# Token mixing between two long passes: its weights loaded in the attention pass, the norm beside the token product, the values multiplied by the output weights beside the softmax

## The chip, the core and the metric

The kernel runs on one core of a Trainium2 chip. TensorE (PE) multiplies matrices; its weight loads are listed apart as PEld. VectorE (DVE) and ScalarE (ACT) work elementwise and read what PE has written, GpSimd (POOL) works elementwise in on-chip memory and issues the indirect DMAs, SyncE (SP) issues the plain ones. The metric is the device time of one execution in microseconds (us): a median of three runs, beside one more execution that the hardware profiler recorded.

## What is computed

A graph convolution with normalisation over 50000 nodes of 256 features, then an attention over slices. This is the second half, where the change lies:

```python
x = x + _L0_gnn_ref(_layernorm(x, axis=-1), W1, b1, W2, b2, edge_index)
...
fx_mid = (x @ W_fx + b_fx).reshape(B, N, H, D).transpose(0, 2, 1, 3)
x_mid = (x @ W_x + b_x).reshape(B, N, H, D).transpose(0, 2, 1, 3)
slice_weights = jax.nn.softmax((x_mid @ W_slice + b_slice) / temp, axis=-1)
slice_norm = slice_weights.sum(axis=2)
slice_token = jnp.einsum('bhnc,bhng->bhgc', fx_mid, slice_weights)
slice_token = slice_token / (slice_norm[..., None] + 1e-05)
q = slice_token @ W_q
k = slice_token @ W_k
v = slice_token @ W_v
attn = jax.nn.softmax(jnp.einsum('bhgc,bhkc->bhgk', q, k) * SCALE, axis=-1)
out_slice = jnp.einsum('bhgk,bhkc->bhgc', attn, v)
out_x = jnp.einsum('bhgc,bhng->bhnc', out_slice, slice_weights)
return out_x.transpose(0, 2, 1, 3).reshape(B, N, INNER) @ W_out + b_out
```

There are 8 heads of 64 columns and 64 slices each, so 512 slice columns in all. The softmax over slices is taken for each node; the attention itself is between 64 slices, once per head, and so small.

## The kernel before

The nodes, padded to 50176, are worked on in 392 tiles of 128 rows, four tiles to a group; groups go round a ring of four buffers. Each stage is one block: within it the engines run their own programs and meet at semaphores, and at its end all engines wait for each other. The stages are, in order: the judging of the edges with some constants (`judge_edges`), the degrees, a first transform, the first convolution (`first_conv`), the attention pass (`second_conv`), the mixing (`mix_tokens`), and the writing (`write_output`).

The **attention pass** gathers rows by indirect DMA (`gather`, on POOL), collects them on PE (`collect`, L1613 and L1615), makes the rows `x1`, the logits and the slice weights of each tile, and stores both: `x1` (L1343) and `slice_weights` (L1347). PE adds each tile's slice weights times the normalised rows `y` into two accumulators (`add_tokens`, L1649). Column 255 of `y` holds ones, so one row of these sums is the norm of each slice. At the pass's end DVE copies the accumulators to `token_sums` (L1597). The accumulated rows are centred, so a last column of `W_fx` is taken away from the others (L1782) and the bias takes its place as a row (L1717).

The **mixing** is one chain. PE spreads the norm row over all partitions with a mask, `pick_last`, that POOL builds (L1730). DVE adds a small number (`m_safe`), takes the reciprocal (`m_inv`) and scales `token_sums` into `mean_t` (L1779). SP meanwhile loads all weights of the mixing. PE multiplies by `w_fx` (L1737), the token product; then come queries and keys (L1741, L1742), values (L1744), scores (L1748), a softmax of one pass over all heads (L1789 to L1798), the transposes of the probabilities (L1752), probabilities times values (L1756), and the product with the output weights (L1761, L1762), whose two-head form needs `out_t`, a zeroed buffer with heads in alternating halves. The result is `mixed`, 512 by 256. Matrix products of plain 32-bit floats are two instructions each.

The **writing** reads `slice_weights` and `x1` back, a group at a time and three groups ahead, turns each tile (L1882), splits it in a high part by ACT (`o_hi`, L1894) and a rest by DVE (`o_lo`, L1924), multiplies by the split `mixed` (L1869, L1870, L1873), adds `x1` and the bias, and stores. `mixed` is split at its opening (L1908, L1910), and its first three groups are loaded there.

Two rules of the code matter for the order. An engine takes its instructions strictly as written, so whatever stands behind a waiting instruction waits too. And SP's loads are issued in the order of its program, each taking SP some tenths of a microsecond.

Of the kernel before, what the change touches and what calls it, by code (L numbers as in the profile page):

```python
# [5 lines left out]
F32 = mybir.dt.float32  # L6
# [4 lines left out]
ALU = mybir.AluOpType  # L11
# [141 lines left out]
def judge_edges(nc, m):  # L153
# [3 lines left out]
    with ExitStack() as ctx:  # L157
# [33 lines left out]
        def _(pool):  # L191
# [19 lines left out]
            pool.wait_ge(consts, 14)  # L211
# [8 lines left out]
            pool.wait_ge(selected, 2 + m.chunks)  # L220
# [1060 lines left out]
def second_conv(nc, m, near):  # L1281
# [6 lines left out]
    with ExitStack() as ctx:  # L1288
# [44 lines left out]
        def _(sp):  # L1333
# [14 lines left out]
            for g in range(RING):  # L1348
                load(g, g)
            loop(sp, m, group)  # L1350
            for b in range(2):
                sp.wait_ge(x1_stored[b], 8 * m.ng)
# [100 lines left out]
        def _(dve):  # L1453
# [140 lines left out]
            make_inverse(m.nt - 1, 1)  # L1594
            dve.wait_ge(tokens_ok, last_tile + 1)
# [85 lines left out]
def mix_tokens(nc, m):  # L1681


    with ExitStack() as ctx:
        sb = lambda n, s, d=F32: ctx.enter_context(nc.sbuf_tensor(n, s, d))
        sem = lambda n: ctx.enter_context(nc.semaphore(n))
        ps = lambda n, s: ctx.enter_context(nc.psum_tensor(n, s, F32))
        w_fx, fx_last = sb("w_fx", [P, KD, HEADS * HD]), sb("fx_last", [P, HEADS * HD])
        pick_last = sb("pick_last", [P, P])
        w_q, w_k, w_v = sb("w_q", [HD, HD]), sb("w_k", [HD, HD]), sb("w_v", [HD, HD])  # L1690
        w_out = sb("w_out", [HD, HEADS, D])
        safe, inv = sb("m_safe", [P, HS]), sb("m_inv", [P, HS])
        mean_t = sb("mean_t", [P, KD, HS])
        token_t = sb("token_t", [HD, HS])
        q_t, k_t, v = sb("q_t", [HD, HS]), sb("k_t", [HD, HS]), sb("v", [SL, HS])
        top, total, inv_total = sb("m_top", [SL, HEADS]), sb("m_total", [SL, HEADS]), sb("m_inv_total", [SL, HEADS])
        shifted, expd, probs, probs_t = (sb(n, [SL, HS]) for n in ("m_shifted", "m_expd", "probs", "probs_t"))

        out_t = sb("out_t", [HD, HEADS, P])
        bank = [ps(f"mix{i}", [P, HS]) for i in range(4)]  # L1700
        inputs_in, zero_ok, step, made = sem("m_inputs_in"), sem("m_zero_ok"), sem("m_step"), sem("m_made")
        exp_ok, lessened, bias_in = sem("m_exp_ok"), sem("m_lessened"), sem("m_bias_in")
        picked = sem("m_picked")
# [5 lines left out]
        @block.sync  # L1709
        def _(sp):  # L1710
            sp.dma_start(w_fx[:, :, :], m.w_fx_dram.rearrange("(k p) n -> p k n", p=P)).then_inc(inputs_in, 16)
            sp.dma_start(fx_last[:, :], m.w_fx_dram[D - 1:D, :].partition_broadcast(P)).then_inc(inputs_in, 16)
            for to, of in ((w_q, m.w_q_dram), (w_k, m.w_k_dram), (w_v, m.w_v_dram)):
                sp.dma_start(to[:, :], of).then_inc(inputs_in, 16)
            sp.dma_start(w_out[:, :, :], m.w_out_dram.rearrange("(h c) n -> c h n", c=HD)).then_inc(inputs_in, 16)
            sp.wait_ge(lessened, 2)
            sp.dma_start(w_fx[P - 1:P, KD - 1, :], m.b_fx_dram).then_inc(bias_in, 16)  # L1717

        @block.gpsimd
        def _(pool):  # L1720
            pool.memset(pick_last[:, :], 0.0).then_inc(picked, 1)
            pool.wait_ge(picked, 1)
            pool.affine_select(out=pick_last[:, :], in_=pick_last[:, :], compare_op=ALU.not_equal, fill=1.0,
                               base=-(P - 1), pattern=[[0, P]], channel_multiplier=1).then_inc(picked, 1)
            pool.memset(out_t[:, :, :], 0.0).then_inc(zero_ok, 1)

        @block.tensor
        def _(pe):
            pe.wait_ge(picked, 2)
            pe.matmul(bank[2][:, :], pick_last[:, :], m.token_sums[:, KD - 1, :], start=True, stop=True  # L1730
                      ).then_inc(made, 1)
            pe.wait_ge(inputs_in, 96)
            pe.wait_ge(bias_in, 16)
            pe.wait_ge(step, 4)
# [8 lines left out]
            for h in range(HEADS):  # L1743
                done = pe.matmul(bank[2][0:SL, head(h)], token_t[:, head(h)], w_v[:, :], start=True, stop=True)  # L1744
# [291 lines left out]
```

## Time and profile before

| | |
|---|---|
| median of three runs | 3911.0 us (3909.0 to 3913.46) |
| the profiled execution | 3918.12 us |
| its span, first to last instruction | 3916.5 us |
| PE busy | 3724.4 us (95%) |
| DVE, ACT, POOL busy | 3313.8, 2233.5, 2394.1 us |
| granted clock of PE, mean over the span | 0.981 of 2.4 GHz |
| attention pass, from its first load | 1477.55 us |
| mixing, from SP's first load | 3125.56 us |
| writing, from its first turned tile | 3175.26 us |

Times of the trace count from the span's start. The profiled execution took 1.6 us more than its span, and 7.1 us more than the median run. An engine's share of busy time is an average over all stages; what a change in one stage is worth has to be read in that stage. In the rows further down, a bracket at a row's end gives the idle time of that engine before the row and what ended it.

### The profile page before, as it was taken

To read this page: it belongs to the slowest core of one execution; us is meant where nothing else is said; L and a number is where in the kernel's file an instruction comes from. 1 tells how busy PE (TensorE), PEld (TensorE's weight loads), DVE (VectorE), ACT (ScalarE), POOL (GpSimd) and SP (SyncE) were. 2 spreads that over 40 slices of the span, in tenths; PEclk is the share of its full clock that TensorE was granted. 3 is DMA by queue.
4 is the path that set the end of the run, shared out by engine and by line. 5 is a ranking of instruction groups with operands and counts; after the bars stand their busy time and mean duration, and the time that the engine had idled before them with its cause. 6 is when DMAs were issued, how large, how long until landed. Compare 5 with 4: busy or idle time off the path is not lost. (4 is left out here: it accounts for less than half of the span.)

```text
span 3916.5 us, 101845 instructions
## 1 busy us (share of the span) xinstructions
PE 3724.4 (95%) x21733; PEld 3064.1 (78%) x21734; DVE 3313.8 (85%) x9229; ACT 2233.5 (57%) x7648; POOL 2394.1 (61%) x3169
## 2 busy tenths in 40 slices
PE   3899979999999996999999999999999879999999
PEld 2899968888888884666666666666666579999999
DVE  8999969999999987999999999999999645555555
ACT  0577746666666674666666666666666413333332
POOL 0677767788778766666666666666666323333333
PEclk9999989999999997999999999999999979999999
DMA  1788868888888874444444444444444357777886
GB/s 27 232 263 263 264 205 277 270 279 275 270 275 273 275 240 147 160 164 156 161 155 164 159 161 161 161 161 161 160 161 162 116 192 281 278 278 280 281 280 232
DMA packets 436679, 828.60 MB, mean 212 GB/s; under 512 B 32131, under 2 KB 335491, under 8 KB 411396
## 3 DMA queue, kind: packets, MB, share of 16 engines
q1 hardware_dynamic: 398852, 723.88, 54.5%
q0 software_dynamic: 37632, 102.81, 8.9%
q14 instruction: 156, 1.28, 0.1%
q8 instruction: 39, 0.64, 0.1%
HBM read 465.85 MB, written 360.71 MB: 211 GB/s over the span
## 5 line engine op out<-in xcount | busy, mean ns | idle before, releaser
L1649 PE MATMUL tokens_n<-weights_n,y 128*128 128x512 f32 x1564 | 735.3, 593 | 0.0
L1903 POOL TENSOR_TENSOR o_base<-o_x,b_out 128x256 f32<-128x256 f32 x392 | 276.6, 734 | 497.4 <-DVE o_out L1918 448.7
L1079 PE MATMUL agg_n<-got_n,hot_n 128*128 x2352 | 542.9, 381 | 26.9 <-DMA got_n<-messages,src_now_n 23.1
L1894 ACT ACTIVATE o_hi<-o_turned 128x512 fp32r<-128x512 f32 x392 | 234.4, 598 | 522.5 <-PE o_turned L1882 522.5
L1431 POOL TENSOR_TENSOR weights_n<-expd_n,inv_total_n 128x512 f32<-128x512 f32 x392 | 456.4, 1164 | 117.3 <-DVE inv_total_n L1526 117.3
L1079 PEld LDWEIGHTS agg_n<-got_n,hot_n 128*128 128x128 f32 x2352 | 448.3, 191 | 90.9 <-issue 29.9
L1924 DVE TENSOR_TENSOR o_lo<-o_turned,o_hi 128x512 fp32r<-128x512 f32 x392 | 271.7, 693 | 266.3 <-ACT o_hi L1894 266.3
L1613 PE MATMUL agg_n<-got_hi_n,hot_n 128*128 x1176 | 454.0, 416 | 34.5 <-DVE got_n L1508 34.5
L1392 ACT ACTIVATE expd_n<-logits_n,neg_top_n 128x64 f32<-128x64 f32 x1568 | 463.7, 307 | 0.0
L971 POOL DMA_INDIRECT got_n<-messages,src_now_n x392 | 408.5, 1042 | 85.6 <-issue 56.5
L1414 POOL DMA_INDIRECT got_n<-messages,src_now_n x392 | 404.0, 1031 | 90.5 <-issue 59.3
L1373 ACT ACTIVATE y<-x_n,mean_shift_n,rstd_n 128x255 f32<-128x255 f32 x392 | 235.1, 600 | 364.2 <-DVE mean_shift_n L1501 347.4
L1421 POOL TENSOR_TENSOR rstd_n<-var_n,half 128x1 f32<-128x1 f32 x392 | 221.3, 565 | 354.5 <-DVE var_n L1494 353.8
L1869 PE MATMUL o_product<-mixed_hi,o_hi 128*128 128x256 f32 x1568 | 424.9, 304 | 0.0
L978 POOL TENSOR_TENSOR base_n<-base_n,b 128x256 f32<-128x256 f32 x392 | 335.1, 856 | 141.2 <-ACT base_n L1015 136.8
L1649 PEld LDWEIGHTS tokens_n<-weights_n,y 128*128 128x128 f32 x1564 | 266.5, 190 | 188.0 <-issue 187.6
L1870 PE MATMUL o_product<-mixed_lo,o_hi 128*128 128x256 f32 x1568 | 393.0, 283 | 0.0
L1101 PE MATMUL product_n<-w_n,cent_t_n 128*128 128x256 f32 x1568 | 370.6, 379 | 0.0
L688 POOL TENSOR_TENSOR t_cent<-t_rows,t_mean_var 128x256 f32<-128x256 f32 x392 | 232.3, 621 | 200.5 <-DVE t_mean_var L623 200.5
L1613 PEld LDWEIGHTS agg_n<-got_hi_n,hot_n 128*128 128x128 f32 x1176 | 224.6, 191 | 128.0 <-issue 127.9
L1633 PE MATMUL logits_n<-logit_hi,y_hi_n 128*128 128x512 f32 x784 | 315.7, 403 | 0.9 <-ACT expd_n L1392 0.8
L1392 ACT ACTIVATION_READ_ACCUMULATOR expd_n<-logits_n,neg_top_n 128x1 f32 x1568 | 316.0, 202 | 0.0
(197 smaller groups left out, 10213.0 us busy)
## 6 DMA issues: line engine op xcount, KB each, us to landing
slice_weights<-weights_n SPq DMA_DIRECT2D x98, 1024.0 KB, 4.0
o_weights<-slice_weights SPq DMA_DIRECT2D x98, 1024.0 KB, 6.1
t_rows<-in_x SPq DMA_DIRECT2D x98, 512.0 KB, 4.5
messages<-t_out SPq DMA_DIRECT2D x98, 512.0 KB, 3.2
own_n<-messages SPq DMA_DIRECT2D x98, 512.0 KB, 5.8
base_n<-in_x SPq DMA_DIRECT2D x98, 512.0 KB, 4.7
messages<-out_n SPq DMA_DIRECT2D x98, 512.0 KB, 3.2
z<-base_n SPq DMA_DIRECT2D x98, 512.0 KB, 3.5
```

Source lines behind the costliest of these rows:

```text
L971: pool.indirect_dma_start(out=got[:, k, :], out_offset=None, in_=own_rows, in_offset=bass.IndirectOffsetOnAxis(ap=src_now[:, b, j:j + 1], ...
L978: pool.tensor_tensor(base[:, b, j, :], base[:, b, j, :], m.b2[:, :], ALU.add).then_inc(base_ok, 1)
L1079: done = pe.matmul(agg[:, j, :], hot[:, b * SLOTS + j, n, :], got[:, bass.ds(k, 1), :].rearrange("p a d -> p (a d)"), start=n == 0, stop=n ...
L1101: done = pe.matmul(product[:, k, i, :], cent_t[:, k, i, c, :], w[:, c, :], start=c == 0, stop=c == KD - 1)
L1392: done = act.activation(expd[:, j % 2, h * SL:(h + 1) * SL], logits[j % 2][:, h * SL:(h + 1) * SL], ACT.Exp, bias=neg_top[:, j % 2, h:h + ...
L1414: pool.indirect_dma_start(out=got[:, k, :], out_offset=None, in_=m.messages[1], in_offset=bass.IndirectOffsetOnAxis(ap=src_now[:, b, j:j + ...
L1431: pool.tensor_tensor(heads(weights[:, b, j, :]), heads(expd[:, j % 2, :]), per_head(inv_total[:, j % 2, :]), ALU.mult).then_inc(weights_ok, 1)
L1613: pe.matmul(agg[:, j % 2, 0:D], hot[:, (b % 2) * SLOTS + j, n, :], got_hi[:, bass.ds(k, 1), :].rearrange("p a d -> p (a d)"), start=n == 0 ...
L1633: pe.matmul(logits[par][:, :], y_hi[:, par, c, :], m.w_hi[:, c, :], start=c == 0, stop=False)
L1649: done = pe.matmul(tokens[c][:, :], m.y[0:rows, b % 2, j, c * P:(c + 1) * P], weights[0:rows, b, j, :], start=at == 0, stop=at == last_tile)
L1869: pe.matmul(product[par][:, :], hi[:, par, c, :], mixed_hi[:, c, :], start=c == 0, stop=False)
L1870: pe.matmul(product[par][:, :], hi[:, par, c, :], mixed_lo[:, c, :], start=False, stop=False)
```

## The change

Five things are changed together.

1. The weights of the mixing are loaded at the start of the attention pass, behind its first four group loads; they stay in on-chip memory of their own for the whole kernel. The column of `W_fx` is taken away at the end of the pass, and the bias row loaded behind the pass's last store. `pick_last` is built among the constants at the kernel's start.
2. The token product takes `token_sums` as they are. The norm's reciprocal is made on 64 partitions and multiplied in when the product is read, so `mean_t` goes.
3. ACT copies the keys; the values are one product of the same kind as queries and keys, transposed (`v_t`).
4. The values of each head are multiplied by that head's output weights (`mix_value`, copied by ACT to `value`) after the scores and ahead of the transposes; the probabilities go straight into the zeroed two-head buffer, now `probs_t`, and the last product is probabilities times `value`. The product of probabilities and values goes.
5. The result is split into its high part and rest as it is read, half by half (`mixed_hi` by ACT, `mixed_lo` by DVE). The first three groups of the writing are loaded at the start of the mixing.

```diff
@@ second_conv, sync @@
             for g in range(RING):
                 load(g, g)
+            sp.dma_start(m.w_fx[:, :, :], m.w_fx_dram.rearrange("(k p) n -> p k n", p=P)).then_inc(m.mix_in, 16)
+            sp.dma_start(m.fx_last[:, :], m.w_fx_dram[D - 1:D, :].partition_broadcast(P)).then_inc(m.mix_in, 16)
...
+            sp.dma_start(m.w_out[:, :, :], m.w_out_dram.rearrange("(h c) n -> c h n", c=HD)).then_inc(m.mix_in, 16)
             loop(sp, m, group)
+            sp.wait_ge(m.fx_lessened, KD)
+            sp.dma_start(m.w_fx[P - 1:P, KD - 1, :], m.b_fx_dram).then_inc(m.fx_bias_in, 16)
@@ second_conv, vector @@
             make_inverse(m.nt - 1, 1)
+            dve.wait_ge(m.mix_in, 96)
+            for k in range(KD):
+                dve.tensor_tensor(m.w_fx[:, k, :], m.w_fx[:, k, :], m.fx_last[:, :], ALU.subtract
+                                  ).then_inc(m.fx_lessened, 1)
             dve.wait_ge(tokens_ok, last_tile + 1)
@@ mix_tokens, sync @@
+            for g in range(RING - 1):
+                sp.dma_start(m.out_weights[:, g, :, :], one_group(weights_dram, g, HS)).then_inc(m.out_rows_in[g], 16)
+                sp.dma_start(m.out_x1[:, g, :, :], one_group(x1_dram, g, D)).then_inc(m.out_rows_in[g], 16)
@@ mix_tokens, tensor @@
-                    done = pe.matmul(bank[3][0:HD, head(h)], w_fx[:, k, head(h)], mean_t[:, k, head(h)],
+                    done = pe.matmul(bank[3][0:HD, head(h)], m.w_fx[:, k, head(h)], m.token_sums[:, k, head(h)],
...
+            pe.matmul(bank[2][0:HD, :], m.w_v[:, :], token_t[:, :], start=True, stop=True).then_inc(v_made, 1)
...
+            pe.wait_ge(v_ok, 1)
+            for h in range(HEADS):
+                done = pe.matmul(value_bank[h // 2][0:SL, h % 2, :], v_t[:, head(h)], m.w_out[:, h, :],
+                                 start=True, stop=True)
+                if h % 2 == 1:
+                    done.then_inc(value_made, 1)
+            pe.wait_ge(probs_ok, 1)
             for h in range(HEADS):
                 done = pe.transpose(bank[0][0:SL, head(h)], probs[:, head(h)], m.ident[0:SL, 0:SL])
...
+            pe.wait_ge(turned_ok, 2)
+            pe.wait_ge(value_ok, HEADS // 2)
@@ mix_tokens, scalar @@
+            act.wait_ge(k_made, 1)
+            act.activation(k_t[:, :], bank[1][0:HD, :], ACT.Copy).then_inc(k_ok, 1)
+            act.wait_ge(shifted_ok, 1)
             act.activation(expd[:, :], shifted[:, :], ACT.Exp, scale=float(HD) ** -0.5).then_inc(exp_ok, 1)
+            for n in range(HEADS // 2):
+                act.wait_ge(value_made, n + 1)
+                act.activation(value[:, 2 * n:2 * n + 2, :], value_bank[n][0:SL, :, :], ACT.Copy).then_inc(value_ok, 1)
+            for n in range(2):
+                act.wait_ge(mixed_made, n + 1)
+                act.activation(m.mixed_hi[:, 2 * n:2 * n + 2, :], bank[2 + n][:, :].rearrange("p (c n) -> p c n", c=2),
+                               ACT.Copy).then_inc(hi_ok, 1)
@@ mix_tokens, vector @@
+            dve.tensor_tensor(token_t[:, :], bank[3][0:HD, :], inv[:, :], ALU.mult).then_inc(token_ok, 1)
...
+                dve.tensor_tensor(m.mixed_lo[:, 2 * n:2 * n + 2, :], bank[2 + n][:, :].rearrange("p (c n) -> p c n", c=2),
+                                  m.mixed_hi[:, 2 * n:2 * n + 2, :].bitcast(F32), ALU.subtract).then_inc(lo_ok, 1)
@@ write_output @@
-            for g in range(RING - 1):
-                load(g, g)
...
-            pe.wait_ge(split, 2)
```

On PE, the whole of the mixing. Before, up to the first step of the last product (out is left of the arrow; `mix` are the result banks in PSUM):

```order
L1730 MATMUL mix<-token_sums,pick_last 128x512
L1737 MATMUL mix<-mean_t,w_fx 64x64 x16
L1741 MATMUL mix<-token_t,w_q 64x512
L1742 MATMUL mix<-token_t,w_k 64x512
L1744 MATMUL mix<-w_v,token_t 64x64 x8
L1748 MATMUL mix<-k_t,q_t 64x64 x8
L1752 MATMUL mix<-ident,probs 64x64 x8
L1756 MATMUL mix<-probs_t,v 64x64 x8
L1761 MATMUL mix<-w_out,out_t 128x256
```

and of the change:

```order
L1738 MATMUL mix<-token_sums,pick_last 128x512
L1744 MATMUL mix<-token_sums,w_fx 64x64 x16
L1748 MATMUL mix<-token_t,w_q 64x512
L1749 MATMUL mix<-token_t,w_k 64x512
L1750 MATMUL mix<-token_t,w_v 64x512
L1754 MATMUL mix<-k_t,q_t 64x64 x8
L1758 MATMUL mix_value<-w_out,v_t 64x256 x8
L1764 MATMUL mix<-ident,probs 64x64 x8
L1770 MATMUL mix<-value,probs_t 128x256
```

The token product no longer reads `mean_t`, eight products with the output weights now stand between the scores and the transposes, and the product of probabilities and values is gone; the last product keeps its size and its eight steps.

On DVE, from the pass's last reciprocal to the copy of the values. Before:

```order
L1526 RECIPROCAL inv_total_f<-total_f 128x8
L1597 COPY token_sums<-tokens_f 128x512 x2
L1288 UNCONDITIONAL_BRANCH
L1989 UNCONDITIONAL_BRANCH
L1771 UNCONDITIONAL_BRANCH
L1774 TENSOR_SCALAR m_safe<-mix 128x512
L1776 RECIPROCAL m_inv<-m_safe 128x512
L1779 TENSOR_TENSOR mean_t<-token_sums,m_inv 128x512 x2
L1782 TENSOR_TENSOR w_fx<-w_fx,fx_last 128x512 x2
L1784 COPY token_t<-mix 64x512
L1787 COPY q_t<-mix 64x512
L1787 COPY k_t<-mix 64x512
```

and of the change:

```order
L1537 RECIPROCAL inv_total_f<-total_f 128x8
L1608 TENSOR_TENSOR w_fx<-w_fx,fx_last 128x512 x2
L1612 COPY token_sums<-tokens_f 128x512 x2
L1291 UNCONDITIONAL_BRANCH
L1997 UNCONDITIONAL_BRANCH
L1790 UNCONDITIONAL_BRANCH
L1793 TENSOR_SCALAR m_safe<-mix 64x512
L1795 RECIPROCAL m_inv<-m_safe 64x512
L1798 TENSOR_TENSOR token_t<-mix,m_inv 64x512
L1800 COPY q_t<-mix 64x512
L1802 COPY v_t<-mix 64x512
```

The two subtractions have moved ahead of `token_sums` into the pass, the two scalings are gone, and the norm's multiplication has taken the place of the copy to `token_t`. (These rows are from the copy of the pass for edges far apart; the one that runs has the same order.)

On SP, the loads of the mixing and the first one of the writing. Before:

```order
L1711 DMA w_fx<-in_w_fx_dram 128x2x512
L1712 DMA fx_last<-in_w_fx_dram 128x512
L1714 DMA w_q<-in_w_q_dram 64x64
L1714 DMA w_k<-in_w_k_dram 64x64
L1714 DMA w_v<-in_w_v_dram 64x64
L1715 DMA w_out<-in_w_out_dram 64x8x256
L1717 DMA w_fx<-in_b_fx_dram 1x512
L1684 UNCONDITIONAL_BRANCH
L1839 UNCONDITIONAL_BRANCH
L1844 DMA o_weights<-slice_weights 128x2048
```

and of the change, from the pass's last store on:

```order
L1350 DMA slice_weights<-weights_f 128x2048
L1361 DMA w_fx<-in_b_fx_dram 1x512
L1291 UNCONDITIONAL_BRANCH
L1997 UNCONDITIONAL_BRANCH
L1725 UNCONDITIONAL_BRANCH
L1729 DMA o_weights<-slice_weights 128x2048
L1730 DMA o_x<-x 128x1024
```

The six weight loads have left this place for the start of the pass, the bias row stands behind the last store, and the writing's first loads are the only ones of the mixing.

## Rows read from the trace of the kernel before

**Rows 1.** Pass, mixing, writing: busy of PE, PEld, DVE, ACT, POOL; clock; DMA; GB/s.

```profile
1500.00:3112.58 1612.58, 1596.61 (x7040) 1087.16 (x7040) 1479.99 (x4775) 1083.73 (x4692) 1065.58 (x1163) 1.00 0.45 157
...
3125.56:3175.26 49.70, 23.28 (x111) 16.24 (x111) 16.75 (x22) 0.63 (x1) 1.45 (x4) 0.50 0.22 69
3175.26:3916.50 741.24, 737.36 (x6272) 736.92 (x6272) 433.78 (x784) 234.36 (x392) 276.59 (x392) 1.00 0.78 275
```

**Rows 2.** Instructions of the mixing in order of time: start, duration, engine, line.

```profile
3125.90 0.20 POOL L1721 MEMSET pick_last<- 128x128 f32 x1 [13.65 <-issue]
...
3126.62 2.08 PE L1730 MATMUL mix<-token_sums,pick_last 128*128 128x512 f32 x2 [14.04 <-POOL pick_last L1723]
...
3129.46 3.35 DVE L1776 RECIPROCAL m_inv<-m_safe 128x512 f32<-128x512 f32 x1
...
3134.86 1.29 DVE L1782 TENSOR_TENSOR w_fx<-w_fx,fx_last 128x512 f32<-128x512 f32 x2 [0.72 <-DMA w_out<-in_w_out_dram]
...
3137.66 3.64 PE L1737 MATMUL mix<-mean_t,w_fx 128*64 128x64 f32 x32 [8.97 <-DMA w_fx<-in_b_fx_dram]
...
3142.08 1.96 PE L1741 MATMUL mix<-token_t,w_q 64*64 64x512 f32 x2 [0.78 <-DVE token_t L1784]
...
3143.84 1.91 PE L1742 MATMUL mix<-token_t,w_k 64*64 64x512 f32 x2
...
3149.43 1.96 PE L1748 MATMUL mix<-k_t,q_t 64*64 64x64 f32 x16 [1.97 <-DVE v L1787]
...
3154.47 0.68 DVE L1798 TENSOR_TENSOR probs<-m_expd,m_inv_total 64x512 f32<-64x512 f32 x1
...
3155.20 1.06 PE L1752 MATMUL mix<-ident,probs 64*64 64x64 f32 x8 [3.81 <-DVE probs L1798]
...
3159.04 0.75 DVE L1807 COPY out_t<-mix 64x256 f32<-64x256 f32 x2 [2.06 <-PE mix L1756]
...
3159.84 1.22 PE L1761 MATMUL mix<-w_out,out_t 64*128 64x256 f32 x2 [0.84 <-DVE out_t L1807]
...
3167.07 1.29 DVE L1810 COPY mixed<-mix 128x512 f32<-128x512 f32 x2 [7.29 <-PE mix L1762]
3168.85 0.35 SPq L1844 DMA_DIRECT2D o_weights<-slice_weights  x1
...
3175.26 1.94 PE L1882 MATMUL o_turned<-ident,o_weights 128*128 128x128 f32 x8 [8.22 <-DMA o_x<-x]
```

**Rows 3.** The page's groups of instructions: busy, mean ns of one, idle before.

```profile
L1894 ACT ACTIVATE o_hi<-o_turned 128x512 fp32r<-128x512 f32 x392 | 234.4, 598 | 522.5 <-PE o_turned L1882 522.5
L1431 POOL TENSOR_TENSOR weights_n<-expd_n,inv_total_n 128x512 f32<-128x512 f32 x392 | 456.4, 1164 | 117.3 <-DVE inv_total_n L1526 117.3
...
L1924 DVE TENSOR_TENSOR o_lo<-o_turned,o_hi 128x512 fp32r<-128x512 f32 x392 | 271.7, 693 | 266.3 <-ACT o_hi L1894 266.3
```

**Rows 4.** Start of the attention pass: POOL's seventh gather and PE's first product.

```profile
1489.28 0.95 POOL L1414 DMA_INDIRECT got_n<-messages,src_now_n  x1 [0.30 <-issue]
...
1493.15 0.57 PE L1613 MATMUL agg_n<-got_hi_n,hot_n 128*128 x1 [25.76 <-DVE got_n L1508]
```

**Rows 5.** Start of the first convolution: the same two.

```profile
521.64 0.95 POOL L971 DMA_INDIRECT got_n<-messages,src_now_n  x1 [0.30 <-issue]
...
526.41 4.21 PE L1079 MATMUL agg_n<-got_n,hot_n 128*128 x9 [23.15 <-DMA got_n<-messages,src_now_n]
```

**Rows 6.** End of the attention pass on POOL and DVE.

```profile
3111.21 1.04 POOL L1431 TENSOR_TENSOR weights_n<-expd_n,inv_total_n 128x512 f32<-128x512 f32 x1 [1.17 <-DVE inv_total_n L1526]
...
3112.61 1.29 DVE L1597 COPY token_sums<-tokens_n 128x512 f32<-128x512 f32 x2 [1.48 <-PE tokens_n L1649]
```

**Rows 7.** Start of the kernel: POOL's selections and DVE's reduction.

```profile
6.73 2.99 POOL L218 TENSOR_SCALAR_AFFINE_SELECT below<-below 128x392 f32<-128x392 f32 x4
...
11.37 0.56 DVE L251 TENSOR_REDUCE any_bad<-apart 128x1 f32<-128x392 f32 x1
```

**Rows 8.** A stretch of the writing's opening, columns as in rows 1.

```profile
3180.00:3182.00 2.00, 2.00 (x14) 2.00 (x13) 0.94 (x2) 0.60 (x1) 1.74 (x3) 0.70 1.02 412
```

More of the change, by code:

```diff
@@ L1699, in mix_tokens @@
-        out_t = sb("out_t", [HD, HEADS, P])
+        shifted, expd, probs = (sb(n, [SL, HS]) for n in ("m_shifted", "m_expd", "probs"))
+        probs_t, value = sb("probs_t", [SL, HEADS, P]), sb("value", [SL, HEADS, D])
         bank = [ps(f"mix{i}", [P, HS]) for i in range(4)]
-        inputs_in, zero_ok, step, made = sem("m_inputs_in"), sem("m_zero_ok"), sem("m_step"), sem("m_made")
-        exp_ok, lessened, bias_in = sem("m_exp_ok"), sem("m_lessened"), sem("m_bias_in")
-        picked = sem("m_picked")
+        value_bank = [ps(f"mix_value{i}", [P, 2, D]) for i in range(4)]
@@ L1710, in _ @@
         def _(sp):
[L1711 to L1715, printed above, removed]
@@ L1722, in _ @@
[L1722 to L1725, printed above, removed]
+            pool.memset(probs_t[:, :, :], 0.0).then_inc(zero_ok, 1)
         @block.tensor
         def _(pe):
-            pe.wait_ge(picked, 2)
-            pe.matmul(bank[2][:, :], pick_last[:, :], m.token_sums[:, KD - 1, :], start=True, stop=True
-                      ).then_inc(made, 1)
@@ L1738, in _ @@
                                      start=k == 0, stop=k == KD - 1)
-            done.then_inc(made, 1)
-            pe.wait_ge(step, 5)
-            pe.matmul(bank[0][0:HD, :], w_q[:, :], token_t[:, :], start=True, stop=True)
-            pe.matmul(bank[1][0:HD, :], w_k[:, :], token_t[:, :], start=True, stop=True)
-            for h in range(HEADS):
-                done = pe.matmul(bank[2][0:SL, head(h)], token_t[:, head(h)], w_v[:, :], start=True, stop=True)
-            done.then_inc(made, 1)
@@ L1777, in _ @@
-            dve.wait_ge(step, 2)
-            for k in range(KD):
-                dve.tensor_tensor(mean_t[:, k, :], m.token_sums[:, k, :], inv[:, :], ALU.mult).then_inc(step, 1)
-            dve.wait_ge(inputs_in, 96)
-            for k in range(KD):
-                dve.tensor_tensor(w_fx[:, k, :], w_fx[:, k, :], fx_last[:, :], ALU.subtract).then_inc(lessened, 1)
-            dve.wait_ge(made, 2)
-            dve.tensor_copy(token_t[:, :], bank[3][0:HD, :]).then_inc(step, 1)
-            dve.wait_ge(made, 3)
@@ L1786, in _ @@
-            for n, to in enumerate((q_t, k_t, v)):
-                dve.tensor_copy(to[:, :], bank[n][0:HD, :]).then_inc(step, 1)
-            dve.wait_ge(made, 4)
-            dve.tensor_reduce(top[:, :], heads(bank[3][0:SL, :]), AX.X, ALU.max).then_inc(step, 1)
-            dve.wait_ge(step, 9)
+            dve.wait_ge(norm_made, 1)
+            dve.tensor_scalar(safe[:, :], bank[2][0:HD, :], TOKEN_EPS, None, ALU.add).then_inc(safe_ok, 1)
+            dve.wait_ge(safe_ok, 1)
+            dve.reciprocal(inv[:, :], safe[:, :]).then_inc(inv_ok, 1)
@@ L1814, in write_output @@
+            dve.wait_ge(lo_ok, 2)
 def write_output(nc, m):
```

138 lines of the change are left out of this document (75 added, 63 removed).

## The prediction

> **What bounds the kernel now.** I read the stretches first [rows 1]. The attention pass and the writing of the output keep TensorE (PE) busy for 1596.6 of 1612.6 us and 737.4 of 741.2 us. Between them lie 49.70 us of token mixing in which PE is busy for 23.28, DVE for 16.75, ACT for 0.63 and POOL for 1.45: a chain in which one engine at a time works and the others wait. Nothing that runs before it or after it is short of work, so a microsecond cut from this chain is a microsecond off the end, and a microsecond added to either loop is one on it.
>
> Then the order of time inside the mixing [rows 2]. The reader should follow the releasers in brackets: PE's first product waits for POOL to build a mask; the token product waits 8.97 for a DMA (the bias row of `w_fx`, itself behind six loads and two DVE subtractions); the scores wait for DVE; the last wait is 8.22 for the first rows of `slice_weights` and `x1`, which are asked for only when mixing has ended (3168.85) and let PE go on at 3175.26.
>
> **The change, link by link.** Times are of the profiled execution; PE's columns are taken at the rate of these rows, where the granted clock is 0.50 [rows 1].
>
> *Opening.* The mask is made at the kernel's start, so PE no longer waits for POOL. POOL's own first instruction began at 3125.90, PE's product at 3126.62 [rows 2]. I let PE start at 3125.9: 0.7 gained. Bounds 0 and 1.06 (PE released with SP at 3125.56, where the stretch of [rows 1] begins).
>
> *Norm and token product.* Before, from the first product to the first product on `token_t`: 3126.62 to 3142.08, 15.46. Now the token product takes the raw sums and needs only the weights, so it follows the norm product directly, while DVE makes the reciprocal. DVE's chain: the reciprocal ended at 3129.46 + 3.35 = 3132.81, which is 6.19 after the norm product's start, on 64 partitions instead of 128 but with the same 512 columns, so I keep it. PE's chain: 2.08 + 3.64 = 5.72, just shorter. Then one DVE product from PSUM, 64x512, as in the `probs` row 0.68, and two hand-overs of 0.05: 6.97. Gained 8.5. Were the norm to take half the time, PE's 5.72 would be last and only 0.5 more be gained.
>
> *Queries, keys, values.* Before 3142.08 to 3149.43, 7.35: three products, then three DVE copies. Each 64x512 product takes 1.76 (L1741's start to L1742's); the value product is now of that kind too: 5.28. `q_t` is copied by DVE during the key product, `k_t` by ACT during the value product (an ACT copy of 512 columns takes 0.60 [rows 3]), so the scores start right after: gained 2.1.
>
> *Scores to turned probabilities.* Before, 3149.43 to 3155.20, 5.77, of which PE works for 1.96 and then waits for the softmax. PE now has the values times the output weights queued ahead of the transposes: eight 64x64 by 64x256 products, the size of the old last product (L1761 to the copy that waits for it: 3159.84 to 3167.07, eight products of 0.85 and a tail), hence 6.8. They start when the scores have streamed, about 1.75 in, and end 8.6 after the scores' start; the softmax is ready after 5.72. So they are hidden for 4 us and stand 2.8 out: lost 2.8. What is late next is the transposes, and behind them all that follows. ACT's four copies of values trail them by 0.6, inside the transposes and the next copies.
>
> *Turned probabilities to last product.* Before 3155.20 to 3159.84, 4.64. One product and one copy go; there remain the transposes 1.06, two strided copies (0.75, the `out_t` row) and two hand-overs: 1.9. Gained 2.7.
>
> *Last product to writing.* The product keeps its eight steps, 7.2. Behind it stood two copies, the end of the block, the load: 3167.07 to 3175.26, 8.2. Now the second half is split by ACT (0.60) and DVE (0.69) [rows 3], then comes the block's end, for which SP took 0.49 (copies end at 3168.36, SP issues at 3168.85). The rows were asked for at the start of mixing, some 30 us earlier, against 6.4 needed. With 0.1 for hand-overs: 1.9. Gained 6.3. The first half is split beside the second half's product and costs nothing; if it were not, 1.3.
>
> Sum: 0.7 + 8.5 + 2.1 - 2.8 + 2.7 + 6.3 = 17.5.
>
> *What is moved into the pass.* Six loads (1.3 MB by their shapes) go on SP's queue at the pass's start, behind the four group loads and beside POOL's gathers. SP's next work is far later, so its issue time is free; the engines are shared. PE starts on the seventh gather: issued at 1489.28, taking 0.95, PE at 1493.15, so 2.92 after it [rows 4]. At the first convolution, where eight group loads instead of four are ahead, PE starts 3.82 after the seventh gather [rows 5], and there without the splitting that ACT and DVE do here, which I put at 1.1 at most. So the price lies between 0 and 2.0. The extra 1.3 MB are less than that and the seventh gather is issued late: I take 0.3.
>
> At the pass's end DVE gets the two subtractions (1.29 [rows 2]) between its last reciprocal and `token_sums`, where it idled for 1.48 waiting for PE [rows 6]: hidden, with 0.2 to spare; without that cover they would cost 1.29. They do run beside POOL's last `weights` product, 1.04 here against a mean of 1.16 [rows 3, 6]. I take 0.1, the difference; bounds 0 and 1.29. The Trainium skill (GPSIMD Engine Reference, section 1, Specifications) says that GpSimd shares its SBUF interfaces with VectorE and meets contention from DVE instructions with two SBUF inputs, which these are. By that rule POOL could be held for the whole 1.29, the store behind it too, and the sum be 1.2 smaller; the row's mean has such neighbours in it throughout and shows a tenth of that.
>
> The bias row is issued after the last store and has the 12 us between `token_sums` (3113.90) and POOL's start at 3125.90 to land. The mask at the kernel's start adds two short POOL instructions (0.20 was one): POOL's selections end at 9.72 and DVE's reduction, for which the block waits, at 11.93 [rows 7]: free, 0.5 otherwise.
>
> Net 17.5 - 0.4 = 17.1. The profiled execution took 3918.12 (span 3916.5 and 1.6 around it), 7.1 over the median of 3911.0 (3909.0 to 3913.46), so: profiled 3901.0, median **3894**.
>
> **The rivals.**
>
> *1. The clock rises inside the mixing.* PE was granted 0.50, which is 1.2 GHz, to the end of the mixing [rows 1], although its last product kept it at work for 7.2 us without a break [rows 2]; it rose to 2.4 only at about 3181, 5.9 us into the writing (0.70 is the mean from 3180 to 3182 [rows 8]). The last product uses 64 rows, the writing 128. Of the new chain only the opening, 5.7 us, has 128 rows; all the rest has 64. So the rows speak for a low clock, or for a short rise that does little. If it did rise there and stay: products for queries, keys, values 2.6 less, scores 0.9, values hidden (2.8 not lost), transposes 0.5, last product 3.6, and up to 3 of the writing's opening: 10 to 13 more, median about 3882. The Trainium skill (TensorE: Matmul & The Clock Gate, Part 1) says the throttled clock is the default and sustained activity releases it. By that rule a chain with its gaps closed would be the fast one, and the answer this rival's 3882; the 64-row product of 7.2 us [rows 2] did not obey it. Chance 0.14.
>
> *2. The entry into the writing costs what the load hid.* When PE itself was ready for its new block is not seen before 3175.26; it may have been as late as that. For it: after the pass, 12 us go by with no engine at work. Against: SP issued 0.49 after DVE's last copy. At most 5.9 of the 6.3 are then lost: up to 3900. Chance 0.10.
>
> *3. The weights hold back the gathers* by the full 2.0: 3896. Chance 0.04.
>
> *4. Slower: the pass slips.* 15 KB per partition stay occupied through the kernel and every buffer of the pass moves. If one PE or DVE instruction of the pass's step grew, PE, busy for 99% of it [rows 1], would pass it on 392 times: 17.1 / 392 = 44 ns per tile cancel the gain, 64 ns (25 us) make it slower, at 3919. Nothing in the loop's code changes, and no row shows such a thing. Chance 0.06, half of it on the slower side.
>
> **How the numbers follow.** The likeliest case has 0.66: 3894, in its own bounds 3892 to 3898 (opening 1.06, against gathers 2.0 and POOL 1.29). Range 3884 to 3900: it takes rivals 2 and 3 whole and part of 1. About 0.2% (7.8 us) is what a measurement can tell from no change. Faster by more: all but rival 4, 0.94; within 0.03, slower 0.03.
>
> **What would show it.** PE's token product following its norm product with no wait; `token_t` 6.9 after the norm's start; no gap between the value product and the scores; the transposes waiting for no engine but PE's own `value` products, some 3 us after `probs`; the first `o_turned` 2 us after the last mixing product, with no DMA as its releaser, near 3158 on this trace's clock; PE's start in the pass within 0.3 of 1493.15. The forecast is wrong if the granted clock is 1.0 in the mixing, if an idle stretch without a releaser stands before `o_turned`, or if the pass is longer than 1612.6.

## The result, and the profile after

The changed kernel takes 3902.48 us (median of 11 runs, 3899.54 to 3907.99), the kernel before beside it 3911.44 (11 runs, 3909.0 to 3915.34): ratio 0.9974 [0.9966, 0.9982], so 10.2 us faster (7.0 to 13.3). The forecast was 17.1 faster, at 3894 in a range from 3884 to 3900: the direction was right, the size too large, and the time lies 2.5 above the range. Two later lots of the same kernel (a lot is a set of runs taken together, with runs of the kernel before among them) gave 3899.07, ratio 0.9966 [0.9953, 0.9978], and 3899.53, ratio 0.9967 [0.9955, 0.9979]: 13.3 and 12.9 faster. The changed kernel's profiled execution took 3901.08 (span 3899.2).

The first view is that of [rows 1] for the changed kernel: pass to its last token product, mixing from SP's first load, writing.

```profile
1500.00:3115.38 1615.38, 1599.22 (x7046) 1089.02 (x7046) 1482.57 (x4779) 1084.26 (x4693) 1066.41 (x1163) 0.99 0.45 157
3129.14:3158.90 29.76, 25.38 (x96) 15.91 (x97) 11.13 (x14) 4.66 (x8) 0.96 (x2) 0.56 0.41 160
3158.90:3899.20 740.30, 736.39 (x6272) 735.95 (x6272) 433.45 (x784) 234.08 (x392) 276.64 (x392) 1.00 0.78 271
```

The pass's stretch is 2.8 us longer (1615.38 against 1612.58), one of the signs by which the forecast was to be wrong. The mixing went from 49.70 us to 29.76, with PE busy for 25.38 of them. Its mean granted clock is 0.56 and no longer 0.50, because of one stretch at 2.4 GHz:

```profile
3135.40:3138.81 3.41, 2.56 (x8) 0.73 (x7) 1.37 (x2) 0.43 (x1) 0.00 (x0) 1.00 1.00 405
```

Inside the mixing (start, duration, engine, line; the answer to [rows 2]):

```profile
3128.95 2.07 PE L1738 MATMUL mix<-token_sums,pick_last 128*128 128x512 f32 x2 [13.57 <-issue]
...
3131.78 3.35 DVE L1795 RECIPROCAL m_inv<-m_safe 64x512 f32<-64x512 f32 x1
...
3132.55 3.01 PE L1744 MATMUL mix<-token_sums,w_fx 128*64 128x64 f32 x27 [0.81 <-issue]
...
3135.68 0.68 DVE L1798 TENSOR_TENSOR token_t<-mix,m_inv 64x512 f32<-64x512 f32 x1 [0.55 <-PE mix L1744]
3136.41 1.07 PE L1748 MATMUL mix<-token_t,w_q 64*64 64x512 f32 x2 [0.85 <-DVE token_t L1798]
...
3139.26 1.91 PE L1754 MATMUL mix<-k_t,q_t 64*64 64x64 f32 x16
...
3140.97 7.03 PE L1758 MATMUL mix_value<-w_out,v_t 64*64 64x256 f32 x16
...
3144.24 0.69 DVE L1813 TENSOR_TENSOR probs<-m_expd,m_inv_total 64x512 f32<-64x512 f32 x1
...
3147.93 1.06 PE L1764 MATMUL mix<-ident,probs 64*64 64x64 f32 x8
...
3149.82 1.22 PE L1770 MATMUL mix<-value,probs_t 64*128 64x256 f32 x2 [0.84 <-DVE probs_t L1820]
...
3157.68 0.69 DVE L1823 TENSOR_TENSOR mixed_lo<-mix,mixed_hi 128x512 fp32r<-128x512 f32 x1 [2.72 <-ACT mixed_hi L1787]
...
3158.90 1.94 PE L1891 MATMUL o_turned<-ident,o_weights 128*128 128x128 f32 x8 [1.89 <-PEq L1699]
```

No wait in it is ended by a DMA any more: the three long ones of before (8.97 for the bias row, 8.22 for the first rows, 3.81 for the softmax) are gone, the last because PE is busy with the values until 3147.93 while `probs` is ready at 3144.93.

The loss is at the start of the attention pass. SP's issue of the last of the six loads, POOL's seventh gather and PE's first product there; the last two answer to [rows 4]:

```profile
1483.36 0.64 SPq L1358 DMA_DIRECT2D w_out<-in_w_out_dram  x1
...
1486.66 0.95 POOL L1425 DMA_INDIRECT got_n<-messages,src_now_n  x1 [0.31 <-issue]
```

```profile
1496.17 0.58 PE L1628 MATMUL agg_n<-got_hi_n,hot_n 128*128 x1 [28.69 <-DVE got_n L1519]
```

Before, PE began 2.92 after that gather's end; now it is 8.56. The view of the DMA from 1476 to 1500 shows first what all plain loads together took (packets, MB, share of the 16 DMA engines' time in these 24 us), then the issues, among them the gathers beside the six loads (KB each, median us from issue to landing). The stretches from 8 to 16 us after DVE's first instruction of the pass show the share of the DMA engines (last but one):

```profile
q1 hardware_dynamic: 1760, 3.46, 48.2%
...
w_fx<-in_w_fx_dram SPq DMA_DIRECT2D x1, 512.0 KB, 8.6
w_out<-in_w_out_dram SPq DMA_DIRECT2D x1, 512.0 KB, 11.9
...
got_n<-messages,src_now_n POOLq DMA_INDIRECT x13, 6.9
```

```profile
1485.67:1489.67 4.00, 0.00 (x0) 0.00 (x0) 1.15 (x3) 0.83 (x2) 3.08 (x4) 0.50 1.02 273
1489.67:1493.67 4.00, 0.00 (x0) 0.00 (x0) 0.43 (x1) 0.76 (x2) 3.09 (x4) 0.50 1.10 203
```

The same two views of the kernel before:

```profile
q1 hardware_dynamic: 576, 2.10, 23.6%
...
got_n<-messages,src_now_n POOLq DMA_INDIRECT x14, 2.8
```

```profile
1485.59:1489.59 4.00, 0.00 (x0) 0.00 (x0) 1.61 (x4) 1.62 (x5) 3.09 (x4) 0.50 0.36 101
1489.59:1493.59 4.00, 0.43 (x2) 0.44 (x3) 1.36 (x4) 1.49 (x4) 3.09 (x4) 0.50 0.36 109
```

The DMA engines stay full to about 1495.4 instead of 1485, some 10 us longer, a gather lands after 6.9 us instead of 2.8, and `w_out` lands at about 1495.3, just ahead of PE's start. The six loads took as much of the engines' time as the four group loads: 5.9 us of all 16 engines (48.2% less 23.6% of 24 us) for 1.36 MB, against 5.7 us for 2.10 MB; their packets were 1184 against 576. The Trainium skill (DMA: Bandwidth & Descriptors, section "Issuing engines are not separate DMA queues") says that transfers started by SyncE and GpSimd run on the same 16 engines and interleave; the trace agrees.

The pass's end, which answers to [rows 6]:

```profile
3113.84 2.09 DVE L1608 TENSOR_TENSOR w_fx<-w_fx,fx_last 128x512 f32<-128x512 f32 x2
3114.00 1.38 POOL L1442 TENSOR_TENSOR weights_n<-expd_n,inv_total_n 128x512 f32<-128x512 f32 x1 [1.17 <-DVE inv_total_n L1537]
3115.85 1.28 DVE L1612 COPY token_sums<-tokens_n 128x512 f32<-128x512 f32 x2
```

The subtractions took 2.09 instead of 1.29 beside POOL's product, which took 1.38 instead of 1.04, so the copy starts late: the sums are done 1.76 after PE's last token product, before it was 1.33.

### The profile page after: what moved, and what is told of

The parts are those of the page before. It is cut to its first block and busy times, and to the rows that moved or that the text cites. A ratio compares the mean times of both kernels' runs of the same rounds, so it can differ in the third digit from the quotient of the medians.

```text
span 3899.2 us, 101820 instructions
## 1 busy us (share of the span) xinstructions
PE 3726.2 (96%) x21719; PEld 3062.5 (79%) x21720; DVE 3310.3 (85%) x9223; ACT 2237.4 (57%) x7655; POOL 2391.0 (61%) x3169
```

## The experiments

Each run's trace was cut at the same three places. The table holds, in us: PE's first product of the pass after DVE's first instruction there (`src_now`); from that product to the last token product; from the end of `token_sums` to the first `o_turned`; and the longest stretch of the mixing at 2.4 GHz.

| run | start | loop | mixing | at 2.4 GHz |
|---|---|---|---|---|
| before, first trace | 15.56 | 1619.43 | 61.35 | 0 |
| before_again | 12.89 | 1619.54 | 60.74 | 0 |
| before_rows_early | 15.51 | 1619.15 | 58.34 | 0 |
| before_with_loads | 19.03 | 1620.49 | 61.01 | 0 |
| changed, first trace | 18.49 | 1619.21 | 41.77 | 3.41 |
| after_again | 18.46 | 1618.80 | 42.04 | 3.42 |
| after_beside | 19.12 | 1619.29 | 37.10 | 10.24 |
| weights_after_first_round | 15.37 | 1620.98 | 44.65 | 0 |
| weights_in_last_groups | 12.89 | 1619.36 | 44.14 | 0 |
| last_groups_again | 12.89 | 1619.57 | 43.87 | 0 |
| padded_only | 18.58 | 1619.95 | 36.62 | 13.66 |
| padded_to_128_rows | 12.90 | 1619.79 | 37.01 | 13.65 |
| padded_again | 12.85 | 1618.77 | 36.26 | 13.65 |
| weights_in_mixing | 12.85 | 1618.69 | 52.82 | 0 |

**Both kernels again.** No edit.

> The kernel before, unchanged, as a second trace of it. The profiled execution of before that the forecast was made from took 3918.1 us, 7 over the median of its runs (3911.4). Theory A (that execution was long in the very stages that the change touches: the end of the pass, the pause behind it or the mixing): this trace takes about 3911 and has a span from the copy to token_sums to the first turned tile of the writing of about 54 us instead of 61.3. Theory B (it was long elsewhere, by chance, and the change itself costs some 8 us outside the mixing): 61.3 again, and the 7 us are missing in the first convolution, the pass's loop or the writing. Ratio to the kernel before 1.000 in either.

> The changed kernel, unchanged, as a second trace of it, on the same chip as the others. Its first trace had PE's first product of the pass at 1496.2 (18.5 after the pass's first load, before 15.6) and 41.8 us from the copy to token_sums to the first turned tile. Theory A and B: both numbers again within 0.5, and 9 us less than the kernel before (ratio 0.9974). Under A the other stages are as long as in before_again; under B they are longer by some 8 us in all.

Measured: before 3911.66 beside 3912.58, ratio 0.9998 [0.9989, 1.0007]; changed 3899.07, ratio 0.9966 [0.9953, 0.9978]. The mixing of before is as long as in its first trace, so theory A fell: that trace was no unlucky one there. At the pass's start it was: POOL's first gather took 3.97 in it, and in the second

```profile
1478.35 1.16 POOL L1414 DMA_INDIRECT got_n<-messages,src_now_n  x1 [10.14 <-DVE src_now_n L1458]
```

and PE started after 12.89 instead of 15.56. In all traces of the changed kernel the first gather took 1.16, so against an equal start the loads cost 5.6, against the long one 2.9.

**The loads behind the first round of groups.**

```diff
+                if isinstance(it, int) and it == 0 and b == RING - 1:
+                    sp.dma_start(m.w_fx[:, :, :], ...).then_inc(m.mix_in, 16)
...
```

> The changed kernel with one move: the six weight loads stand behind the store of the fourth group's slice weights (first turn of the ring) and not at the pass's start, where they run beside the first gathers. Theory (the loads beside the gathers hold PE's start back by 2.9 us, and nothing gives that back): PE's first product of the pass again about 15.6 after the pass's first load, total 2.9 less than after_again (about 3899.5). Rival (the late start is made up later, since something else sets the pass's pace): PE starts earlier but the pass ends when it did, total as after_again within 0.7.

Measured: 3900.72 (5 runs), ratio 0.9964 [0.995, 0.9978]; not to be told from the changed kernel, so the 2.9 us expected were not gained. PE's start came back to 15.37, but the loop took 1.7 to 2.2 longer than in the changed kernel's three traces: beside these loads it fell 3.8 behind within four tiles, and made up some 1.3 of it in the next dozen. At both places tried with gathers in flight, PE fell behind.

**Only the writing's first rows, early.** The kernel before, with its first three group loads moved into the mixing, behind the bias row.

```diff
             sp.dma_start(w_fx[P - 1:P, KD - 1, :], m.b_fx_dram).then_inc(bias_in, 16)
+            for g in range(RING - 1):
+                sp.dma_start(m.out_weights[:, g, :, :], one_group(weights_dram, g, HS)).then_inc(m.out_rows_in[g], 16)
...
```

> The kernel before with one part of the change: the writing's first three groups are loaded in the mixing, behind the bias row, and not at the writing's opening. Theory (the load's landing was all that PE waited for there): the split of mixed on DVE, 2.0 behind the end of the mixing, is next, PE's first turned tile comes 2.1 to 2.5 after the last copy of mixed instead of 6.9, so 4.4 less than before (about 3907). Rival (the entry into a block costs PE several us that the load hid): the first turned tile is still 5 or more after the last copy, less than 2 gained.

Measured: 3910.66, ratio 0.9994 [0.9985, 1.0003], no difference that stands clear. The trace says why so little:

```profile
3168.34 1.26 DVE L1910 CAST mixed_hi<-mixed 128x1024 fp32r<-128x1024 f32 x1 [0.53 <-PEq L1684]
...
3169.64 1.62 DVE L1912 TENSOR_TENSOR mixed_lo<-mixed,mixed_hi 128x1024 fp32r<-128x1024 f32 x1
...
3171.32 1.97 PE L1884 MATMUL o_turned<-ident,o_weights 128*128 128x128 f32 x8 [4.83 <-DVE mixed_lo L1912]
```

With the rows there, PE waits 4.83 for DVE's split instead of 8.22 for the DMA. Its first turned tile comes 3.5 after the last copy of `mixed` (3167.82) instead of 6.9, where 2.1 to 2.5 was expected: the split is next, as the theory had it, but longer. The split was hidden behind the load, and the load behind the split; the forecast's 6.3 needed both parts of the change.

**The loads in the last groups**, where no gather is in flight.

```diff
+                if isinstance(it, int) and it == m.iters - 2 and b == 2:
+                    sp.dma_start(m.w_fx[:, :, :], ...).then_inc(m.mix_in, 16)
...
```

> The changed kernel as it is, on the same chip as the next three, for comparison. It should repeat: 8.6 to 13.5 us faster than before in the median, PE's first product of the pass 18.5 us after the pass's first DVE instruction, 42 us from token_sums to the first o_turned.

> The six weight loads are issued behind the store of the fourth group from the end of the pass, when the last gather has long been made. Theory (the loads cost what they take from the first gathers): PE's first product of the pass comes back to 12.9 or 15.5 us after the pass's first DVE instruction (18.5 with the loads there), nothing is held up in the loop (1619.0 to 1619.6 from PE's first product to the last token product), the mixing stays at 42: the median 3 to 5.6 us below the changed kernel. Rival (such a load costs the same wherever PE is busy, as the run with the loads behind the first round of groups hinted): the loop or its end grows by 2 to 4 us and the median is that of the changed kernel within 1.5. Rival 2 (the start of the pass is bimodal anyway and the loads only pick the later mode): 15.5 and no more than 3 gained.

> A second trace of the kernel with the loads in the last groups, without zeros, to see how often the clock rises in the mixing. Theory (64 rows do not bring it up for long): 41 to 45 us from token_sums to the first o_turned, the median 15 to 18 below before. Rival (chance): 37 or so as the changed kernel once showed, the median 20 or more below before in this lot.

Measured: the changed kernel 3899.53, ratio 0.9967 [0.9955, 0.9979]; with the loads late 3896.23, ratio 0.9962 [0.9948, 0.9975], and in another lot 3898.0 beside 3914.67, ratio 0.9953 [0.9939, 0.9966]. PE starts where it does without loads:

```profile
1488.99 0.58 PE L1629 MATMUL agg_n<-got_hi_n,hot_n 128*128 x1 [23.09 <-DVE got_n L1520]
```

The traces give 5.6 to 6.2 back at the start, and the loop pays nothing that shows. The median moved by 3.3 only, and the two intervals overlap, so that this place is better in the time is not shown. Its mixing showed no rise of the clock, which the changed kernel's traces had, and that takes 2.1 to 7.0 (44.14 against 42.04 and 37.10).

**The loads back in the mixing**, with the subtractions and the bias row, ahead of the rows.

```diff
@@ mix_tokens, sync @@
+            sp.dma_start(m.w_fx[:, :, :], ...).then_inc(m.mix_in, 16)
...
+            sp.wait_ge(m.fx_lessened, KD)
+            sp.dma_start(m.w_fx[P - 1:P, KD - 1, :], m.b_fx_dram).then_inc(m.fx_bias_in, 16)
```

> The changed kernel with the six loads, the two subtractions and the bias row back in the mixing, ahead of the rows of the writing; everything else as changed. Theory (moving them is worth the wait that it removes, less what it costs in the pass): token product 11 us after the norm product as before, so 8 to 11 us more from token_sums to the first o_turned (50 to 53), against 2.9 to 5.6 less at the pass's start and 0.45 less at its end: 3 to 8 us slower than the changed kernel, and 3 to 8 faster than before. Rival (the loads at the pass's start cost nothing in most executions): 8 us or more slower than the changed kernel.

Measured: 3906.5 (11 runs), ratio 0.9979 [0.997, 0.9988]: 7.0 over the changed kernel between the medians, inside the theory's 3 to 8 (4.7 by the ratios, whose intervals overlap a little). The token product waits again:

```profile
3132.92 3.64 PE L1740 MATMUL mix<-token_sums,w_fx 128*64 128x64 f32 x32 [9.96 <-DMA w_fx<-in_b_fx_dram]
```

Moving the loads is worth its price, but the price is real: 10.8 to 15.7 more in the mixing, of which the pass's start gives back 5.6 to 6.3. Part of the 10.8 to 15.7 is the clock, which did not rise here; against the traces of the new chain without a rise (43.87 to 44.65) it is 8.2 to 9.0, which leaves some 2 to 3 for the move.

**The price by itself.** The kernel before, with six loads of the same shapes at the pass's start into memory that nothing reads.

```diff
             for g in range(RING):
                 load(g, g)
+            sp.dma_start(m.x_fx[:, :, :], m.w_fx_dram.rearrange("(k p) n -> p k n", p=P)).then_inc(m.mix_in, 16)
...
             loop(sp, m, group)
+            sp.wait_ge(m.mix_in, 96)
```

> The kernel before with six loads of the same shapes and sources at the same place in the pass, into memory that nothing reads; its own loads in the mixing stay, and SP waits for the six at the pass's end. It measures the disputed price by itself. Theory (the loads hold up the first gathers): PE's first product of the pass 18.5 to 19.1 us after the pass's first DVE instruction, the rest as before, and the median 3 to 6 us above before, the more where before's own start is the short one of 12.9. Rival (the forecast's bound): no more than 2 above before, the start within 2 of 15.5.

Measured: 3917.97 (11 runs) against 3914.67, ratio 1.0011 [1.0002, 1.002]: 3.3 between the medians, 4.3 by the ratio (0.8 to 7.8).

```profile
1496.60 0.58 PE L1620 MATMUL agg_n<-got_hi_n,hot_n 128*128 x1 [29.23 <-DVE got_n L1515]
```

PE's start is that of the changed kernel, 19.03 after DVE's, with nothing else changed. The loop of this one trace is also 0.9 to 1.3 longer than in the three of before. The interval reaches below the forecast's upper bound of 2.0; the start in the trace, 3.5 to 6.1 later, does not.

**Zeros to fill 128 rows.** The products of the mixing from the queries on, but for the transposes, get 64 more rows of zeros, written by POOL beside the chain; once with the loads at the pass's start, twice with them in the last groups.

```diff
-        q_t, k_t, v_t = sb("q_t", [HD, HS]), sb("k_t", [HD, HS]), sb("v_t", [HD, HS])
+        q_t, k_t, v_t = sb("q_t", [P, HS]), sb("k_t", [P, HS]), sb("v_t", [P, HS])
...
+            for to in (token_t, m.w_q, m.w_k, m.w_v, q_t, k_t, v_t):
+                pool.memset(to[HD:P, :], 0.0).then_inc(padded_ok, 1)
...
```

> The changed kernel with the 64-row operands of the mixing filled up to 128 rows and nothing else; with the loads at the pass's start and in the last groups, each with and without zeros, that makes four kernels. Theory (rows bring the clock up): 5 to 8 us below the changed kernel, as between the two with the loads in the last groups, some 17 to 21 below before; 37 us or less from token_sums to the first o_turned. Rival (rises of the clock come by chance there): the same median as the changed kernel within 2 us, 11 to 14 below before, and 37 to 44 us in its trace.

> As the one with the loads in the last groups, and every operand of 64 rows in the mixing is filled up with 64 rows of zeros, so that queries, keys, values, scores, values times output weights and the last product go over 128 rows (the transposes keep 64); the zeros are written by POOL beside the chain. Theory (products over 64 rows do not bring the granted clock up, those over 128 do): the clock rises some 5 to 10 us into the mixing and stays, so queries to values, scores, output products and last product take half their time, and 7 to 10 us are gained over the kernel with the loads in the last groups. Rival (rows do not matter, pauses do): the clock stays at 0.50 but for a short rise, and the time is the same within 1.5 us; the zeros cost at most 1 us.

> A second trace of the padded kernel with the loads in the last groups. Theory (rows): 35 to 38 us from token_sums to the first o_turned again, with the clock high from the queries or the values to the last product, and the median 20 to 25 below before. Rival (chance): 42 or more in this trace, and the median that of the one without zeros within 2 us.

Measured: 3893.34, ratio 0.9947 [0.9934, 0.9961]; 3889.73, ratio 0.9941 [0.9927, 0.9955]; 3887.32, ratio 0.9929 [0.9915, 0.9942]. With the loads in the last groups, in the two lots that hold both, no run with zeros is as slow as the fastest without: 3888.08 to 3892.42 against 3893.36 to 3903.12, and 3883.55 to 3890.88 against 3892.54 to 3898.56. That is 6.5 and 10.7 between the medians; 7 to 10 was expected. With the loads at the pass's start the two kernels were not run in one lot; there the ratios to before, 0.9947 against 0.9966 to 0.9974, differ by 7 to 11 us. The mixing of the last pair in stretches, columns as above (the clock is the last but two), first without zeros and then with:

```profile
3123.54:3133.00 9.46, 7.53 (x36) 4.58 (x37) 4.71 (x3) 0.00 (x0) 0.94 (x1) 0.50 0.84 314
3133.00:3156.10 23.10, 20.41 (x61) 11.96 (x59) 6.41 (x11) 4.66 (x8) 0.00 (x0) 0.50 0.19 79
```

```profile
3120.30:3130.00 9.70, 7.75 (x37) 4.74 (x38) 4.71 (x3) 0.00 (x0) 6.67 (x10) 0.50 0.85 307
3130.00:3133.35 3.35, 3.35 (x6) 0.81 (x5) 0.68 (x1) 0.59 (x1) 0.00 (x0) 0.50 1.02 426
3133.35:3147.00 13.65, 10.37 (x68) 7.68 (x67) 6.15 (x11) 4.90 (x9) 1.72 (x3) 1.00 0.12 36
```

Without zeros PE stays at 1.2 GHz for 23.10 us in which it is busy for 20.41. With them it rises to 2.4 in all three traces 12.8 to 13.0 us after the norm product's start, later than the 5 to 10 expected, about where PE passes from the values to the scores, and stays there past the last product; it falls once more 1.2 to 1.7 us into the writing, for 3.4 us. Up to the rise the two chains of the last pair keep the same times: the scores start 12.95 us after the norm product without zeros and 12.94 with them:

```profile
3134.24 3.67 PE L1769 MATMUL mix_value<-w_out,v_t 128*64 128x256 f32 x16
3138.21 0.63 PE L1775 MATMUL mix<-ident,probs 64*64 64x64 f32 x8 [0.31 <-DVE probs L1825]
...
3142.81 0.59 PE L1783 MATMUL mix<-value,probs_t 128*128 128x256 f32 x2
```

The values times output weights take 3.67 instead of 7.03, so that PE waits for the softmax again, by 0.31. That the clock rises by chance is against three traces of three and the runs' times. Nor does it go with where the clock had fallen: that was 0.4 to 0.6 us after the end of `token_sums` in the three traces with zeros, and 0.2 ahead of it to 0.6 after it in the three of the new chain that show no rise. It was 1.2 to 1.8 after it in the changed kernel's three, so their short rises may go with it, which six traces are too few to show. Why the zeros bring the clock up was not tried. `padded_again` is the fastest version, 27.8 us faster than before by its ratio (22.7 to 33.3).

## Why the prediction missed

**Right but for two terms: the mixing, link by link.** The links measured, beside the forecast: opening 0.9 (0.7), from the end of `token_sums`; norm and token product 8.0 (8.5), 15.46 to 7.46; queries, keys, values 4.5 (2.1), 7.35 to 2.85; scores to transposes 2.9 lost (2.8), 5.77 to 8.67; transposes to last product 2.75 (2.7); last product to writing 6.3 (6.3), 15.42 to 9.08. Together 19.6, from 61.35 to 41.77. The 0.5 too little in the second link is a pause of PE inside the token product (0.81, with no releaser), so that PE and not the reciprocal was last there. The 2.4 too much in the third link is the clock, at 2.4 GHz for 3.41 us there; `weights_in_last_groups`, without a rise, has 5.18 there, 2.2 gained. The three traces of the new chain without zeros and without a rise have a mixing of 43.87 to 44.65, which is 16.7 to 17.5 below that of the first trace: the forecast's 17.5 is their upper end. The longest wait that is left is the 11.82 from the end of `token_sums` to the first product, in which no engine works; the forecast let it stand, and no run asked for its cause.

**Right in part: the clock.** Rival 1 had it rise and stay, or rise briefly "that does little". In the changed kernel it rose for 3.4 us twice and for 10.2 once, worth 1.8 to 7.6 us against the three traces without a rise, and fell again. The Trainium skill's rule (TensorE: Matmul & The Clock Gate, Part 1), that sustained activity brings the clock up, holds in the runs with zeros; the 23.10 us above went against it, and there the measurement decides.

**Right: rival 2 fell.** The entry into the writing is 1.89, with no DMA as its releaser.

**Wrong: "I take 0.3" for the loads beside the gathers, and "the price lies between 0 and 2.0".** It is 3.3 to 4.3 by the run that measures nothing else, and 2.9 to 6.2 in the traces. The working said that "the seventh gather is issued late". It read this from [rows 4], where POOL's first gather took 3.97 and pushed the rest back. In the changed kernel it took 1.16, and the seventh gather was issued 2.7 us after the last of the six loads had been issued (1484.00 to 1486.66):

```profile
1478.58 3.97 POOL L1414 DMA_INDIRECT got_n<-messages,src_now_n  x1 [10.14 <-DVE src_now_n L1458]
```

```profile
1478.66 1.16 POOL L1425 DMA_INDIRECT got_n<-messages,src_now_n  x1 [10.14 <-DVE src_now_n L1469]
```

In the first convolution, which gave the bound, that distance was 5.8 (515.81 to 521.64), again with a long first gather:

```profile
511.06 4.03 POOL L971 DMA_INDIRECT got_n<-messages,src_now_n  x1 [13.04 <-DVE src_now_n L860]
...
514.09 1.72 SPq L825 DMA_DIRECT2D own_n<-messages  x1
```

The other premise, that the "extra 1.3 MB are less than that", meaning less than four group loads, holds in bytes and not in time: the six loads kept the engines as long as four group loads did (5.9 us and 5.7, above). No trace has the loads there and a long first gather, so how the price splits between the two premises stays open. Rival 3 had the right mechanism, with a bound and so a price that were too small.

**Wrong, and small: the pass's end.** The subtractions cost 0.4 (1.76 less 1.33), the forecast had 0.1. The Trainium skill's rule on shared SBUF interfaces (GPSIMD Engine Reference, section 1) speaks for the cause, and both durations rose as it says; the loss is a third of the 1.2 that the prediction worked out by it. In `weights_in_mixing`, where no POOL instruction runs beside them, the subtractions took 1.29 and POOL's last product of the pass 1.04.

**Wrong: the step from the profiled execution to the median.** The forecast for the profile, 3901.0, was met at 3901.08, but by terms that offset each other: 19.6 in the mixing for 17.5, 2.9 and 0.4 lost in the pass for 0.3 and 0.1, and 1.0 shorter in the writing. Then 7.1 was taken off because the profile of before lay that far above its median. The changed kernel's lay 1.4 below its own. 2.7 of the 7.1 is the long first gather (15.56 against 12.89), which a median run need not have; the rest was not found.

With the measured 3.3 to 4.3 and 0.4 in place of 0.3 and 0.1, the sum is 12.8 to 13.8, near what the second and third lot show (13.3 and 12.9). This keeps the forecast's 17.5 for the mixing; with the 19.6 of the changed kernel's first trace it is 14.9 to 15.9, which their intervals hold too, so the medians do not tell the two apart. The first lot's 10.2 has 12.8 inside its interval and the others outside. Whether it differs from the other two lots by more than chance stays open.

## What to carry to other kernels

Loads that are moved out of a waiting chain have to land somewhere: put them where no latency-bound transfer is in flight (here behind the last gather, by the traces), not where the issuing queue happens to be idle, and bound their price by what the DMA engines still have to do when the first needed transfer is issued, in time and not in bytes. A bound taken from one trace holds for that trace's order of events only; look whether the event that sets it has two lengths. When a short chain of PE has been closed up, look at its granted clock next: here it decided some 7 us of the mixing (44 to 37).

## What was not expected of the hardware

- POOL's first gather of the pass takes 1.16 or 3.97 us, also among executions of one kernel, and moves PE's start by 2.7.
- The granted clock of one chain differed between executions: 0, 3.4 or 10.2 us at 2.4 GHz with 64-row products; 13.65 us in each of the three with 128 rows.
- PE paused inside the token product, after five of its 32 instructions, for 0.81 to 1.9 us, with no releaser in the profile, in all nine traces of the new chain in which that product follows the norm product directly; where it waits for the bias row it ran through in 3.64. This made PE, not the reciprocal, the last one before `token_t`, by 0.55 in the changed kernel's first trace. The cause was not sought.
